# Edge-loop side work on GpSimd, a fused residual on VectorE and an uneven output split in a four-layer graph network

**Trace summary.** How to read it: one execution, slowest core, us unless ns; L and a number is a source line. 1 busy time by engine, 2 the same in 40 slices (tenths; PEclk the granted TensorE clock), 3 DMA queues, 4 the chain that set the end, 5 groups by cost and what they waited for, 6 DMA issues and landing times.

```text
span 174.2 us, 2954 instructions
## 1 busy us (share of the span) xinstructions
PE 163.6 (94%) x937; PEld 120.0 (69%) x939; DVE 131.0 (75%) x386; ACT 121.2 (70%) x316; POOL 95.8 (55%) x104
## 2 busy tenths in 40 slices
PE   7899999979999999999699999999999989799993
PEld 2246994534599899965467777777777756689861
DVE  1699939995259786685899999898989917796441
ACT  2287974943898888637798999999999920277200
POOL 2197074330899999029176877767767650560010
PEclk9999999999999999999999999999999999999999
DMA  6999999994406000000000000896000000000001
GB/s 142 415 401 423 419 418 356 413 421 145 169 4 241 4 0 0 4 2 0 0 2 0 0 0 4 256 448 261 0 4 2 0 0 0 0 4 0 0 0 60
DMA packets 4108, 21.85 MB, mean 125 GB/s; under 512 B 717, under 2 KB 1485, under 8 KB 2174
## 3 DMA queue, kind: packets, MB, share of 16 engines
q1 hardware_dynamic: 3822, 21.26, 31.6%
q10 hardware_dynamic: 272, 0.42, 0.7%
HBM read 21.42 MB, written 0.26 MB: 124 GB/s over the span
## 4 chain that ended last, share of the span: by engine, by line
PE 81%; DVE 11%; ACT 4%; issue 2%; POOL 1%; DVEq 0%
PE bank L1042 11%; PE bank L1000 9%; PE bank L1052 4%; PE bank L919 4%; PE bank L1049 4%; PE bank L865 4%; PE bank L1033 4%; PE bank L1044 4%; PE bank L1034 4%; PE bank L982 4%; PE bank L983 3%; PE bank L984 3%; PE bank L903 3%; PE bank L1101 3%; PE bank L966 2%
## 5 line engine op out<-in xcount | busy, mean ns | idle before, releaser
L390 POOL TENSOR_TENSOR ac_lo<-prod,ac_hi 128x512 fp32r<-128x512 f32 x32 | 41.0, 1282 | 18.4 <-ACT ac_hi L517 18.4
L511 ACT ACTIVATE ysel<-oh,cols 128x128 f32<-128x128 f32 x96 | 31.3, 394 | 0.0
L1042 PE MATMUL bank<-ysel,prod 128*128 128x384 f32 x64 | 25.9, 486 | 0.9 <-DVE prod L770 0.9
L330 POOL TENSOR_TENSOR rstd<-ve,neghalf 128x1 f32<-128x1 f32 x6 | 4.0, 663 | 37.8 <-DVE ve L581 37.8
L372 POOL TENSOR_SCALAR gsel<-src_i,iota_p 128x128 fp32r<-128x128 int32 x32 | 23.8, 765 | 0.0
L420 ACT ACTIVATE tpw<-bank 128x512 f32<-128x512 f32 x29 | 15.7, 598 | 10.4 <-PE bank L887 10.1
L517 ACT ACTIVATE ac_hi<-prod 128x512 fp32r<-128x512 f32 x32 | 19.9, 622 | 1.0 <-DVE prod L767 1.0
L1044 PEld LDWEIGHTS bank<-oh,prod 128*128 128x128 f32 x64 | 12.1, 189 | 8.5
L767 DVE TENSOR_TENSOR prod<-bank,tpw 128x384 f32<-128x384 f32 x32 | 17.4, 544 | 0.0
L1000 PE MATMUL bank<-hT,w 128*128 128x128 f32 x128 | 16.9, 277 | 0.0
L1000 PEld LDWEIGHTS bank<-hT,w 128*128 128x128 f32 x128 | 15.5, 191 | 0.8 <-issue 0.5
(11 more groups left out here) (176 smaller groups left out, 403.2 us busy)
## 6 DMA issues: line engine op xcount, KB each, us to landing
w<-in_w SPq DMA_DIRECT2D x8, 1024.0 KB, 17.0
l2w<-in_l2w SPq DMA_DIRECT2D x2, 2048.0 KB, 10.1
wqk<-in_wqk SPq DMA_DIRECT2D x1, 2048.0 KB, 9.9
src_i<-in_srow SPq DMA_DIRECT2D x2, 1024.0 KB, 8.6
wv<-in_wv SPq DMA_DIRECT2D x1, 1024.0 KB, 12.1
wout<-in_wout SPq DMA_DIRECT2D x1, 1024.0 KB, 15.5
brow<-in_brow SPq DMA_DIRECT2D x1, 768.0 KB, 13.5
feat_wm<-in_feat ACTq DMA_DIRECT2D x1, 280.0 KB, 4.7
```

What stands on the lines that cost most here:

```text
L390: pool.tensor_tensor(ac_lo[b][:, :], prod[b][:, 1:5, :].rearrange("p q u -> p (q u)"), ac_hi[b][:, :], ALU.subtract).then_inc(ac_left, 1)
L511: last = act.activation(ysel[k][:, m, :], one, ACT.Copy, scale=y_of(c, m + 1))
L1042: pe.matmul(P[7][:, 0:384], p[:, 0, :], ysel[k][:, :, :].rearrange("p m n -> p (m n)"), start=first, stop=last, skip_group_check=True)
```

**Old kernel.**

| what | us |
|---|---|
| median of three runs | 175.55 (175.53 to 175.77) |
| the profiled execution's own time | 176.04 |
| its span | 174.2 |
| TensorE busy | 163.6 (94%) |
| VectorE busy | 131.0 (75%) |
| ScalarE busy | 121.2 (70%) |
| GpSimd busy | 95.8 (55%) |
| `ac_lo` on GpSimd (L390), 32 of them | 41.0 busy, 18.4 idle before them |

**Computes.**

```python
def _L1_gnn_ref(...):                     # edge messages, 4096 edges
    ...
    msg0 = jax.ops.segment_sum(m0, receiver, num_segments=num_nodes)
    msg1 = jax.ops.segment_sum(m1, receiver, num_segments=num_nodes)
    o0, o1 = _lin_irreps(msg0, msg1, W_out0, W_out1)
    ...
def _L2_gnn_ref(feat, W1, b1, W2, b2, eps, src, dst):
    neigh = jax.ops.segment_sum(feat[src], dst, num_segments=feat.shape[0])
    rst = (1.0 + eps[0]) * feat + neigh
    h = jnp.maximum(rst @ W1 + b1, 0.0)
    h = h @ W2 + b2
    return h + feat
...
h = jnp.maximum(_layernorm(x), 0.0); x = x + _L0_gnn_ref(h, ...)
h = jnp.maximum(_layernorm(x), 0.0); x = x + _L1_gnn_ref(h, ...)
h = jnp.maximum(_layernorm(x), 0.0); x = x + _L2_gnn_ref(h, ...)
h = jnp.maximum(_layernorm(x), 0.0); x = x + _L3_gnn_ref(h, ...)
```

**Change tried.** Six edits. (1) GpSimd makes both halves of weight blocks 0 and 1: after `ac_lo` of chunks 18 and 22 a rounding copy, after 20 and 24 the subtraction; before the first it waits for the load of `l2w2`. VectorE made them before, at the start of the next layer. (2) ScalarE rounds blocks 2 and 3 before the up-projections instead of among them. (3) The residual `hn*rstd + xs` is one VectorE instruction instead of two on GpSimd, which keeps only the bias add, now earlier. (4) Of the eight transposed messages, four were copied by VectorE from one bank; now two go by ScalarE from bank 0 and two by VectorE from bank 1. (5) The output is cut at column 384 instead of 256, so VectorE copies 384 columns and ScalarE 128, and the two stores follow that cut. (6) The semaphore waits are adapted.

```diff
@@ -36,6 +36,8 @@
 UNROLL = 4
 PATH_SCALE = SILU_2MOM * HID ** -0.5
 LAG = 3
+EARLY_AT = (18, 20, 22, 24)
+OUT_PARTS = (slice(0, 384), slice(384, 512))
 FEAT_ROWS = 32 * (SB - 1) + 2 * RB
 
 
@@ -238,6 +240,7 @@
         bd_done, l1_mm, l1_done = sem("bd_done"), sem("l1_mm"), sem("l1_done")
 
         rst_mm, rst_ready, hb2_ready = sem("rst_mm"), sem("rst_ready"), sem("hb2_ready")
+        l2w2_early_hi, l2w2_early, xs_plus_b2 = sem("l2w2_early_hi"), sem("l2w2_early"), sem("xs_plus_b2")
         up2_mm, up2_act, up2_lo, l2w2_rounded, l2w2_split, down2_step, down2_mm = (
             sem(n) for n in ("up2_mm", "up2_act", "up2_lo", "l2w2_rounded", "l2w2_split", "down2_step", "down2_mm"))
         r3_mm, r3_ready, z3_mm, z3_ready, out_mm = (
@@ -305,10 +308,9 @@
             sp.dma_start(l2w1[:, :, :], l2w1_d).then_inc(in_l2w1, 16)
             sp.wait_ge(prod_ready, F2B)
             sp.dma_start(l2w2[:, :, :], l2w2_d).then_inc(in_l2w2, 16)
-            for g in range(2):
-                half = slice(g * 256, g * 256 + 256)
+            for g, part in enumerate(OUT_PARTS):
                 sp.wait_ge(out_ready[g], 1)
-                sp.dma_start(out_d[:, half], un[:, half]).then_inc(out_sent, 16)
+                sp.dma_start(out_d[:, part], un[:, part]).then_inc(out_sent, 16)
             sp.wait_ge(out_sent, 32)
 
 
@@ -389,14 +391,21 @@
                 pool.wait_ge(ac_rounded, c + 1)
                 pool.tensor_tensor(ac_lo[b][:, :], prod[b][:, 1:5, :].rearrange("p q u -> p (q u)"), ac_hi[b][:, :],
                                    ALU.subtract).then_inc(ac_left, 1)
+
+                if c in EARLY_AT:
+                    j, step = divmod(EARLY_AT.index(c), 2)
+                    if step == 0:
+                        pool.wait_ge(in_l2w2, 16)
+                        pool.wait_ge(prod_ready, 16 + j + 1)
+                        pool.tensor_copy(l2w2_hi[j][:, :], l2w2[:, j, :]).then_inc(l2w2_early_hi, 1)
+                    else:
+                        pool.wait_ge(l2w2_early_hi, j + 1)
+                        pool.tensor_tensor(l2w2_lo[:, j, :], l2w2[:, j, :], l2w2_hi[j][:, :],
+                                           ALU.subtract).then_inc(l2w2_early, 1)
             root(5)
 
-            pool.wait_ge(rst_ready, 2)
-            pool.tensor_tensor(xs[:, :], xs[:, :], brow[:, 2, :], ALU.add).then_inc(hb2_ready, 1)
-            pool.wait_ge(rstd_ready, 5)
-            pool.tensor_scalar(un[:, :], hn[:, :], rstd[:, :], None, ALU.mult).then_inc(hb2_ready, 1)
-            pool.wait_ge(hb2_ready, 2)
-            pool.tensor_tensor(xs[:, :], xs[:, :], un[:, :], ALU.add).then_inc(hb2_ready, 1)
+            pool.wait_ge(h_ready, 6)
+            pool.tensor_tensor(xs[:, :], xs[:, :], brow[:, 2, :], ALU.add).then_inc(xs_plus_b2, 1)
             root(6)
 
 
@@ -537,12 +546,18 @@
             act.wait_ge(bd_done, 1)
             act.activation(msgT[:, 4:7, :], P[7][:, 0:384], ACT.Copy).then_inc(msgT_act, 1)
             act.activation(msgT[:, 7, :], P[7][:, 384:512], ACT.Copy, scale=3.0 ** -0.5).then_inc(msgT_act, 1)
+            act.wait_ge(msgT_mm, 1)
+            act.activation(msgT[:, 0:2, :], P[0][:, 0:256], ACT.Copy).then_inc(msgT_act, 1)
+
+            act.wait_ge(in_l2w2, 16)
+            act.wait_ge(prod_ready, EC)
+            for n in (2, 3):
+                act.activation(l2w2_hi[n][:, :], l2w2[:, n, :], ACT.Copy).then_inc(l2w2_rounded, 1)
             act.wait_ge(rst_mm, 2)
             act.activation(hT[:, 2:4, :], P[1][:, 0:256], ACT.Copy).then_inc(rst_ready, 1)
             act.wait_ge(adjT_mm, 1)
             act.activation(cnt_ds[:, :], P[7][:, 0:128], ACT.Copy).then_inc(adjT_ready, 1)
 
-            act.wait_ge(in_l2w2, 16)
             for j in range(F2B):
                 act.wait_ge(up2_mm, j + 1)
                 if j >= 4:
@@ -553,16 +568,18 @@
                                           bias=cols[:, C_L2B1 + j:C_L2B1 + j + 1])
                 last.then_inc(up2_act, 1)
                 n = j + 2
-                if n < F2B:
-                    if n >= 4:
-                        act.wait_ge(down2_step, n - 3)
-                        act.wait_ge(l2w2_split, n - 3)
+                if 4 <= n < F2B:
+                    act.wait_ge(down2_step, n - 3)
+                    if n < 6:
+                        act.wait_ge(l2w2_early, n - 3)
+                    else:
+                        act.wait_ge(l2w2_split, n - 5)
                     act.activation(l2w2_hi[n % 4][:, :], l2w2[:, n, :], ACT.Copy).then_inc(l2w2_rounded, 1)
             act.wait_ge(hT_ready, 4)
             act.activation(hT[:, 2:4, :], P[1][:, 0:256], ACT.Copy).then_inc(hT_act, 1)
 
             act.wait_ge(out_mm, 2)
-            act.activation(un[:, 256:512], P[6][:, 0:256], ACT.Copy).then_inc(out_ready[1], 1)
+            act.activation(un[:, OUT_PARTS[1]], P[6][:, 0:128], ACT.Copy).then_inc(out_ready[1], 1)
 
 
         @block.vector
@@ -785,8 +802,8 @@
             for g in range(2):
                 dve.tensor_copy(msg[:, 2 * g:2 * g + 2, :],
                                 P[6][:, 256 * g:256 * g + 256].rearrange("p (b n) -> p b n", b=2)).then_inc(msg_dve, 1)
-            dve.wait_ge(msgT_mm, 1)
-            dve.tensor_copy(msgT[:, 0:4, :], P[0][:, :].rearrange("p (b n) -> p b n", b=4)).then_inc(msgT_dve, 1)
+            dve.wait_ge(msgT_mm, 2)
+            dve.tensor_copy(msgT[:, 2:4, :], P[1][:, 0:256].rearrange("p (b n) -> p b n", b=2)).then_inc(msgT_dve, 1)
 
             final = (2 * MUL) ** -0.5 / AVG_NEIGH
             plane = [xs[:, 0:128]] + [xs[:, 128 + m:512:3] for m in range(3)]
@@ -813,21 +830,23 @@
                 dve.tensor_tensor(l2w2_lo[:, j, :], l2w2[:, j, :], l2w2_hi[j % 4][:, :],
                                   ALU.subtract).then_inc(l2w2_split, 1)
 
-            dve.wait_ge(in_l2w2, 16)
-            for j in range(2):
-                link(dve.tensor_copy(l2w2_hi[j][:, :], l2w2[:, j, :]))
+            for j in (2, 3):
+                dve.wait_ge(l2w2_rounded, j - 1)
                 split_l2w2(j)
             for j in range(F2B):
 
+                if j == F2B - 1:
+                    dve.wait_ge(xs_plus_b2, 1)
+                    link(dve.scalar_tensor_tensor(out=xs[:, :], in0=hn[:, :], scalar=rstd[:, :], in1=xs[:, :],
+                                                  op0=ALU.mult, op1=ALU.add))
                 dve.wait_ge(up2_act, j + 1)
                 if j >= 4:
                     dve.wait_ge(down2_step, j - 3)
                 dve.tensor_tensor(hid2_lo[j % 4][:, :], hid2[j % 4][:, :], hid2_hi[j % 4][:, :],
                                   ALU.subtract).then_inc(up2_lo, 1)
-                if j + 2 < F2B:
+                if 4 <= j + 2 < F2B:
                     dve.wait_ge(l2w2_rounded, j + 1)
                     split_l2w2(j + 2)
-            dve.wait_ge(hb2_ready, 3)
             residual(3, 6, down2_mm, 2)
 
 
@@ -843,7 +862,7 @@
             dve.wait_ge(z3_mm, 1)
             dve.tensor_copy(zT[:, :], P[4][0:F3 + 1, 0:128]).then_inc(z3_ready, 1)
             dve.wait_ge(out_mm, 1)
-            dve.tensor_copy(un[:, 0:256], P[5][:, 0:256]).then_inc(out_ready[0], 1)
+            dve.tensor_copy(un[:, OUT_PARTS[0]], P[5][:, 0:384]).then_inc(out_ready[0], 1)
 
 
         @block.tensor
@@ -1065,13 +1084,15 @@
             for j in range(4):
                 if j % 2 == 0:
                     pe.wait_ge(msg_dve, j // 2 + 1)
-                last = pe.transpose(P[0][:, j * 128:(j + 1) * 128], msg[:, j, :], ident[:, :])
-            last.then_inc(msgT_mm, 1)
+                last = pe.transpose(P[j // 2][:, j % 2 * 128:(j % 2 + 1) * 128], msg[:, j, :], ident[:, :])
+                if j % 2:
+                    last.then_inc(msgT_mm, 1)
 
             pe.wait_ge(msgT_act, 2)
             planes = ((7, 1, 0, 0), (4, 2, 1, 3), (5, 2, 2, 3), (6, 2, 3, 3))
             for n, (j, g, _, _) in enumerate(planes):
                 pe.matmul(P[2 + n][:, 0:128], msgT[:, j, :], wo[:, g, :], start=True, stop=False)
+            pe.wait_ge(msgT_act, 3)
             pe.wait_ge(msgT_dve, 1)
             for n, (_, _, j, g) in enumerate(planes):
                 pe.matmul(P[2 + n][:, 0:128], msgT[:, j, :], wo[:, g, :], start=False, stop=True).then_inc(l1_mm, 1)
@@ -1093,7 +1114,10 @@
 
             def down2(j):
                 pe.wait_ge(up2_lo, j + 1)
-                pe.wait_ge(l2w2_split, j + 1)
+                if j < 2:
+                    pe.wait_ge(l2w2_early, j + 1)
+                else:
+                    pe.wait_ge(l2w2_split, j - 1)
                 down_block(j, F2B, hid2_hi, hid2_lo, l2w2_hi, l2w2_lo, (3, 6), down2_step, down2_mm)
 
             for f in range(F2B):
@@ -1111,8 +1135,8 @@
             keep_clock(4)
 
             pe.wait_ge(res_ready, 4)
-            for g in range(2):
-                pe.matmul(P[5 + g][:, 0:256], ident[:, :], xs[:, g * 256:g * 256 + 256], start=True, stop=False,
+            for g, part in enumerate(OUT_PARTS):
```

(5 more changed lines are left out.)

**Predicted.** It took TensorE as the limit in the edge loop, 1.79 us a chunk, and summed 175.55 + 2.7 (loop) - 0.9 (next layer) - 0.05 (messages) + 0.35 (output) = 177.65; it expected 177.6 us, between 175.8 and 178.6.

**Effect.** The edit cost 0.73% of the run time.

The kernel became slower: 176.95 us median (176.82 to 177.47, six runs) against 175.64 (175.53 to 176.02, six runs), a ratio of 1.0073 with a 95% interval of 1.0059 to 1.0086, or 1.3 us. The profiled execution took 177.36 us with a span of 175.5, 1.3 more than the span before.

What follows compares the result with a forecast made beforehand.

Steps and rivals of the forecast that it cites:

- the loop's term: Edge loop: GpSimd's wait and inserted work hold TensorE, 2.2 us at chunk 19 plus about 0.5 later, loss 2.7.
- The load lands at about 121.9 and GpSimd waits for it: Edge loop, behind chunk 18: l2w2's load, issued at 109.2, lands 12.7 later, after chunk 18's remainder ends at 119.06.
- The rival: Edge loop: data usable near 120.5, copy only 0.6, TensorE waits 0.2, layer's gain remains: 175.1 us; chance of faster 0.11.
- The rounding copy takes 1.28 us, so TensorE stands still 2.2 us: Edge loop, chunk 19: copy and remainder, 1.28 each, end at 124.4; the matmul wants the remainder at 122.2.
- The three smaller estimates for later pieces: Edge loop, three later GpSimd insertions: 1.28 each against 1.02 free in two chunks, 0.2 to 0.3 each, about 0.5 lost.
- The next layer gains 0.9, and the fused residual brings nothing, as it was hidden before: Next layer's start: without VectorE's weight halves the first down block gains 0.6, the next 0.3; the residual was already hidden.
- the sum: Next layer's start: 0.6 from TensorE's up-projection passes ending near 153.3, plus 0.3 at the next block, gain 0.9.
- The message stage, between the loop and the next layer, gains 0.1 at most: Message stage: gain 0.1 us at most, as TensorE's own matmuls fill that time.
- The uneven output cut loses 0.35: Kernel's end: VectorE's 384-column copy follows a longer matmul, so both stores are issued about 0.35 us later.

**Why the prediction was right.**

The forecast was slower, 177.6 us in a range of 175.8 to 178.6; the kernel took 176.95 against 175.64. The main cause of the outcome is that GpSimd, which also makes a term that TensorE needs in every chunk of the edge loop, was told to wait behind chunk 18 for a weight load that lands 3 us later (122.15 against 119.28). That held TensorE for 1.66 us at chunk 19 and for 1.9 us in the whole loop, in which TensorE has no slack. With the same work moved behind chunk 20, where the load has landed, the loop took 54.4 us instead of 56.3 (54.3 in the kernel before), and the kernel 0.9944 times the kernel before (0.9924 to 0.9963). With the load issued at 97.7 instead of 109.4 and the work left behind chunk 18, the ratio was 0.9954 (0.9938 to 0.9971). And the bare wait, added to the kernel before with no work, cost 1.05 us by itself, 1.0061 (1.0046 to 1.0076). So the work costs the loop almost nothing where its data is there, and the wait alone costs 1.05; behind the wait, where GpSimd is late already, the work costs too.

The mechanism was as forecast, but the loss was not: the forecast change was 2.1 us and the measured one 1.3, and 0.8 too much stood in the loop's term.

Point by point:

- *The load lands at about 121.9 and GpSimd waits for it.* Right: it landed at 122.15, GpSimd waited 2.93 us. The rival, that the data is usable when its traffic ends near 120.5 and the kernel comes out faster, was wrong on that and right that the copy takes only 0.6. Traffic falls from 426 to 66 GB/s between 120.0 and 121.0 in the trace after, and the copy starts at 122.21, more than a microsecond later. The Trainium skill ("DMA: Bandwidth & Descriptors", Anatomy of one DMA) puts most of a transfer's fixed 2 us into the confirmation that follows the last byte; that was measured on another issue path than this, but the trace points the same way.
- *The rounding copy takes 1.28 us, so TensorE stands still 2.2 us.* The mis-sized term. The copy has one input and took 0.61; the subtraction, with two inputs of the same size, took 1.28. The stall of chunk 19 was 1.66 us by the start of the matmul (124.10 against 122.22 + 0.22, the shift that the trace already had at chunk 18). The three smaller estimates for later pieces, 0.5 in all, came to 0.25: 1.91 for the whole loop less 1.66. The loop's loss was forecast at 2.7. By the Trainium skill ("GPSIMD Engine Reference", Elementwise) `tensor_tensor` pays about 2.6 cycles an element because two inputs share one read port. The two durations here, a factor of 2.1 between two inputs and one, fit that; no run shows that the port is the reason.
- *The next layer gains 0.9, and the fused residual brings nothing, as it was hidden before.* Right in size (0.94), but the reason was only half of it, and that the residual was hidden was wrong. The gain was put down to taking the weight halves off VectorE. VectorE was late because its second cast took 1.50 us for 0.42 and the subtraction behind it 1.06 for 0.69 while GpSimd's residual instructions ran. With the residual changed alone (the bias add earlier, the rest fused on VectorE) and VectorE still making all halves, the kernel took 0.9937 times the kernel before (0.9922 to 0.9952), and with the early halves and GpSimd's residual kept it took 0.9945 (0.9926 to 0.9964). Either part alone brings the first down block to 2.7 us behind the first up-projection, and then TensorE's own passes are the limit, so the two do not add. That is also why the sum could be right without the contention: it took the time at which TensorE's passes end as the goal, and every way of clearing VectorE reaches it. The early halves, which caused the loss, brought nothing that the changed residual would not have brought alone.
- *The message stage, between the loop and the next layer, gains 0.1 at most.* It gained 0.15 in the traces; no run isolates it.
- *The uneven output cut loses 0.35.* The trace shows 0.35: stores 1.54 us behind the last matmuls' start against 1.19 with the cut put back to 256. The whole kernel with that alone put back was at 1.0055 (1.0034 to 1.0076) of the kernel before, which does not separate from the full change's 1.0059 to 1.0086.

The sum with measured terms is 1.91 - 0.94 - 0.15 - 0.07 + 0.36 = 1.11, where the 0.07 is a gain between the second down block and the output that no run isolates. With the 0.22 by which the profiled execution already lagged before chunk 18 it is 1.33, as the stores and the spans show (1.3). In the medians, where that lag need not count, the change is 1.31 with an interval of 1.04 to 1.51, so 1.11 lies inside it.

**What to carry to other kernels.**

Work slipped into an engine's free time is safe only where its data is already there (here it cost the loop 0.1 us with the data there, and 1.9 without): put the landing time of the load (not the end of its traffic) beside the last moment at which the engine's regular output is wanted, since a wait delays everything queued behind it. If the load is late only because another stands in front of it, as here, the order of the loads is the thing to change. Before moving work off a late engine, compare its instructions with their undisturbed durations; if the same shape takes 0.42 us in one place and 1.50 in another, the neighbour may be the cause and the cheaper thing to move. Two edits that clear the same wait do not add.

**What the runs showed of the hardware.**

- VectorE and GpSimd can hold each other up when both work on on-chip memory; the instruction then takes longer, and no idle time is shown. A VectorE cast of 128x512 took 1.50 us next to a GpSimd `tensor_tensor` and 0.42 without it; it ended at 152.55, 0.3 us after GpSimd's instruction did, and that instruction took 1.70 where it took 1.27 undisturbed. The Trainium skill ("SBUF — State Buffer", SBUF: two separate sides) describes an exclusive lock on a port pair that the two engines share, held for a whole instruction; these durations agree. Beside GpSimd's `tensor_scalar` (one input of 128x512) the traces do not: with the early halves and GpSimd's residual kept, it ran from 151.18 to 153.19, and in the middle of it, at 152.66, a VectorE subtraction of 128x128 with two inputs took its undisturbed 0.29 us; the next one, beside a `tensor_tensor`, took 1.15. The kernel before shows the same: 0.28 at 153.56, inside the `tensor_scalar` of 152.24 to 153.98. What the two engines do there stays open, as the profile's ends on GpSimd are rough. In the edge loop, where VectorE's products read at most one of their inputs from that memory, GpSimd's `ac_lo` kept 1.27 to 1.30 us throughout.
- A GpSimd rounding copy of 128x512 took 0.61 us, ScalarE's 0.62 to 0.63, VectorE's 0.42.
- Two loads of 2 MB issued 0.4 us apart landed after 7.7 and 12.7 us; issued 10.8 us apart each took 7.6 to 7.7. The wait was not only for the load but for the other one in front of it: 7.7 us after its issue at 109.4 would be 117.1 (an estimate), ahead of the end of chunk 18's remainder at 119.28.
- A TensorE stall of 1.5 us in the loop left the granted clock at its upper level of 2.4 GHz (1.00 of it from 122 to 130 us).
